# Graph attention over 128 graphs: x for the transposes is loaded one quarter a slot instead of four quarters every fourth slot

**Trace summary.** The page is one execution under the profiler, slowest core; times in us unless marked ns, Lnnn a source line. Parts: engine busy times, 40 slices in busy tenths (PEclk is TensorE's granted clock), DMA queues, the critical chain, the costliest instruction groups (busy, mean ns, idle before and its releaser), DMA issues.

```text
span 1156.9 us, 26059 instructions
## 1 busy us (share of the span) xinstructions
PE 1107.2 (96%) x8070; PEld 1094.0 (95%) x8070; DVE 999.3 (86%) x3283; ACT 979.3 (85%) x2885; POOL 848.1 (73%) x1029
## 2 busy tenths in 40 slices
PE   3899999999999999999999999999999999999985
PEld 3799999999999999999999999999999999999985
DVE  6689898899889988898888898888888899899883
ACT  4689898888888888889888889888888899889973
POOL 1577877877777777777777777777777777777773
PEclk9999999999999999999999999999999999999996
DMA  9266666566666566666566666466565666665542
GB/s 201 71 160 177 167 168 157 150 176 165 164 165 163 144 176 159 172 169 162 144 168 162 173 165 166 132 175 162 154 157 155 160 171 166 168 179 139 147 130 76
DMA packets 218267, 182.56 MB, mean 158 GB/s; under 512 B 101776, under 2 KB 201744, under 8 KB 218128
## 3 DMA queue, kind: packets, MB, share of 16 engines
q1 hardware_dynamic: 216784, 180.69, 59.5%
q10 hardware_dynamic: 1344, 0.20, 0.1%
HBM read 105.32 MB, written 75.50 MB: 156 GB/s over the span
## 4 chain that ended last, share of the span: by engine, by line
PE 56%; DMA 13%; DVE 9%; ACT 9%; issue 5%; POOL 4%; SPq 3%; POOLq 0%; DVEq 0%
DMA pt<-moved 7%; DMA moved<-turned 6%; PE b_ps L560 5%; PE b_ps L562 5%; PE b_ps L561 5%; PE o_ps L560 4%; PE o_ps L562 4%; PE o_ps L561 4%; ACT probs L336 3%; SPq L222 3%; ACT k_hi L355 3%; PE pc_ps L562 2%; PE a_ps L561 2%; PE c_ps L562 2%; PE pc_ps L560 2%
## 5 line engine op out<-in xcount | busy, mean ns | idle before, releaser
L287 POOL TENSOR_TENSOR probs<-probs,prob_inv 128x768 f32<-128x768 f32 x128 | 188.4, 1472 | 210.5 <-DVE prob_inv L511 210.5
L336 ACT ACTIVATE probs<-neg_scores,neg_max 128x128 f32<-128x128 f32 x768 | 301.2, 395 | 8.4 <-DVE neg_max L456 6.6
L266 POOL TENSOR_TENSOR pt_lo<-pt,pt_hi 128x768 fp32r<-128x768 f32 x128 | 235.3, 1838 | 7.4 <-ACT pt_hi L329 7.4
L456 DVE CUSTOM_DVE_ANT_0 neg_scores<-sc_ps,edge_bias 128x128 f32<-128x128 f32 x768 | 178.6, 282 | 5.2 <-PE sc_ps L562 1.2
L329 ACT CAST pt_hi<-pt 128x768 fp32r<-128x768 f32 x128 | 106.9, 835 | 61.8 <-DMA pt<-moved 60.9
L499 DVE TENSOR_TENSOR ctx_lo<-pc_ps,ctx_hi 64x384 fp32r<-64x384 f32 x256 | 142.1, 555 | 16.9 <-ACT ctx_hi L365 9.5
L250 POOL TENSOR_TENSOR xt_lo<-xt,xt_hi 128x384 fp32r<-128x384 f32 x128 | 130.9, 1023 | 31.7 <-ACT xt_hi L323 21.9
L560 PE MATMUL o_ps<-wf_hi,ctx_hi 128*128 128x384 f32 x384 | 135.0, 351 | 18.0 <-DVE ctx_lo L499 17.7
L365 ACT CAST ctx_hi<-pc_ps 64x384 fp32r<-64x384 f32 x256 | 121.4, 474 | 28.4 <-PE pc_ps L562 22.9
L336 ACT ACTIVATION_READ_ACCUMULATOR probs<-neg_scores,neg_max 128x1 f32 x768 | 144.9, 189 | 0.0
L560 PE MATMUL b_ps<-wv_hi,xt_hi 128*128 128x384 f32 x384 | 131.5, 342 | 6.8 <-DVE k_lo L489 6.7
(11 more groups left out here) (98 smaller groups left out, 3958.1 us busy)
## 6 DMA issues: line engine op xcount, KB each, us to landing
moved<-turned SPq DMA_DIRECT2D x512, 96.0 KB, 1.9
pt<-moved SPq DMA_DIRECT2D x128, 384.0 KB, 3.1
x_quad<-in_x_dram SPq DMA_DIRECT2D x128, 192.0 KB, 4.5
x_in<-in_x_dram SPq DMA_DIRECT2D x128, 192.0 KB, 3.2
out_dram<-normed SPq DMA_DIRECT2D x128, 192.0 KB, 2.4
adj_in<-in_adj_dram SPq DMA_DIRECT2D x128, 16.0 KB, 2.9
stage_q<-in_L_gnn_Wq_dram SPq DMA_DIRECT2D x4, 144.0 KB, 3.4
stage_k<-in_L_gnn_Wk_dram SPq DMA_DIRECT2D x4, 144.0 KB, 5.0
```

The lines of the kernel that those rows point to most:

```text
L266: nc.gpsimd.tensor_tensor(pt_lo[:, r, :].rearrange("k (h a j) -> k h a j", h=HEADS, a=QUADS), pt[:, r, :].rearrange("k (a h j) -> k h a j" ...
L287: nc.gpsimd.tensor_tensor(p, p, r, ALU.mult).then_inc(probs_done, 1)
L336: last = nc.scalar.activation(probs[:, s.half(0), cols], neg_scores[:, cols], ACT.Exp, scale=-1.0, bias=neg_max[:, s.half(0), h:h + 1], ac ...
L456: last = nc.vector.tensor_tensor_reduce(out=neg_scores[:, cols], in0=sc_ps[:, cols], in1=edge_bias[:, s.half(0), :], scale=-1.0, scalar=FL ...
```

**Old kernel.**

| | before |
|---|---|
| median of 3 runs | 1161.43 us (1156.4 to 1162.57) |
| the profiled execution | 1158.74 us, span 1156.9 us |
| TensorE busy | 1107.2 us (96%) |
| VectorE busy | 999.3 us (86%) |
| ScalarE busy | 979.3 us (85%) |
| GpSimd busy | 848.1 us (73%) |
| granted TensorE clock | 0.99 of full speed |
| moved by DMA | 182.56 MB, mean 158 GB/s |
| one DMA of `x_quad` | 192.0 KB, 128 of them |

**Task.**

```python
# B, S, H = 128, 128, 384; 6 heads of 64
q, k, v = heads(x @ Wq + bq), heads(x @ Wk + bk), heads(x @ Wv + bv)
scores = einsum('bhqd,bhkd->bhqk', q, k) / sqrt(64)
probs = softmax(scores + where(adj, 0.0, -9e15)[:, None], axis=-1)
ctx = einsum('bhqk,bhkd->bhqd', probs, v).transpose(0, 2, 1, 3).reshape(x.shape)
out = layernorm(x + ctx @ Wf + bf)          # eps 1e-5, no scale or shift
```

**Change tried.** The loads of `x_quad` leave the start of every fourth slot. Each slot now ends with the load of one quarter, issued behind the read back `pt`; the quarters of a group of four graphs are loaded in four slots in a row. The first of them is in slot 4g-9 for group g (before, all four were in slot 4g-8), the last in slot 4g-6; the transpose of the group's first graph is in slot 4g-5, as before. The wait for the buffer stands before the first quarter. The first two groups are loaded ahead of the slots as before.

```diff
+            def load_quad(group, quad):
+                four = x[LOAD * group:LOAD * (group + 1)].rearrange("g (f i) c -> i (g f) c", i=SIDE)
+                sp.dma_start(x_quad[SIDE * quad:SIDE * (quad + 1), group % 2],
+                             four[:, :, 96 * quad:96 * (quad + 1)]).then_inc(quads_loaded[group % 2], 16)
+
             def load_quads(group):
-                if group >= 2:
-                    sp.wait_ge(xt_done, LOAD * (group - 1))
-                four = x[LOAD * group:LOAD * (group + 1)].rearrange("g (f i) c -> i (g f) c", i=SIDE)
                 for quad in range(QUADS):
-                    sp.dma_start(x_quad[SIDE * quad:SIDE * (quad + 1), group % 2],
-                                 four[:, :, 96 * quad:96 * (quad + 1)]).then_inc(quads_loaded[group % 2], 16)
+                    load_quad(group, quad)
...
             def slot(s):
-                if (s.n + 8) % LOAD == 0 and s.has(8) and s.after(0):
-                    load_quads((s.n + 8) // LOAD)
                 if s.has(2):
...
                     sp.dma_start(pt[:, r, :], moved[r].rearrange("b i a n -> (b i) (a n)")).then_inc(pt_loaded[r], 16)
+                if s.after(-1) and (s.n + 9) // LOAD < GRAPHS // LOAD:
+                    group, quad = divmod(s.n + 9, LOAD)
+                    if quad == 0:
+                        sp.wait_ge(xt_done, LOAD * (group - 1))
+                    load_quad(group, quad)
```

**Predicted.** The prediction took TensorE to set the pace at 8.42 us a slot. Removing bursts (1.17 us) less the new wait (0.75 us), 30 times, gave 13 us less than 1161.4 us: 1149 us, range 1128 to 1170.

**Effect.** The edit cost 2.9% of the run time.

| | before | after |
|---|---|---|
| median | 1161.28 us (1156.4 to 1162.57, 4 runs) | 1194.82 us (1191.88 to 1197.08, 4 runs) |
| ratio | 1 | 1.0293, 95% interval 1.0271 to 1.0316 |
| span of the profiled execution | 1156.9 us | 1193.2 us |
| granted TensorE clock | 0.99 of full speed | 0.99 |
| ScalarE waits for `pt` | 60.9 us, 64 times | 78.5 us, 93 times |

The account below looks back on a forecast made before the run.

Parts of the forecast that it names:

- The new wait: VectorE's transpose of x waits 1.1 to 2.1 us every fourth slot for the last quarter; cost 0.4 to 1.4, taken 0.75 us.
- a fixed 0.7 us of a delay is absorbed: In the burst's slot, ScalarE's 1.86 us wait became 1.17 us of the slot, so about 0.7 us of any delay vanishes.
- The gain from the missing burst: The slot behind four loads of x takes 9.59 us against 8.42; removing 30 bursts saves 1.17 us each, about 35 us.
- The queues have about 5 us from the read back to the next write, so the round trip stays short: In every slot, 192 KB behind the read back fits the queues' gap, so the 1.17 us a burst goes.
- The way to the other side: Quarter lands 4.5 us or more after issue, delaying the next round trip: 1.7 us a group, 16 us more, 1177 us; slower 0.19.

**Why the prediction was wrong.**

The cause of the slowdown: the last of the four quarters of x is issued behind the read back of the probabilities, 2.5 us in the median before VectorE wants to transpose the data, and the data is there 4.0 to 4.6 us after its issue. VectorE waits 55.4 us in all (30 waits, one at the start), and since its program has the transpose ahead of the score maxima, the exponentials and the next write of the probabilities wait with it (ScalarE's wait for the score maxima went from 6.6 to 46.4 us). With every quarter one slot earlier and the traffic otherwise the same, the kernel took 1158.72 us (ratio 0.997) in place of 1194.82 us (1.0293). With the loads left where the change put them and only the transpose moved behind the score maxima, the transpose of the probabilities and the statistics, it took 1155.88 us (0.9941). Either way the loss is gone.

**The new wait: foreseen, sized low.** The prediction said that the last quarter lands too late and costs 0.4 to 1.4 us a group of four graphs, from a wait of 1.1 to 2.1 us (by its own rows 607.7 - 605.53 = 2.2 us at the long end) of which 0.7 us is absorbed. Measured are 1.85 us for a wait and (1.0293 - 0.997) x 1161 / 30 = 1.25 us for its cost (1.1 to 1.4 us by the ends of the intervals), so 0.6 us is absorbed. Both ranges held for the mean. The value put into the sum, 0.75 us, was taken from their short end, because only one quarter lies behind the read back. That argument failed. The quarter lands behind the read back, not beside it: in one slot of the changed kernel the read back `pt` was issued at 586.63 us and in at 590.5, the quarter issued at 587.01 and in at 591.6, and in all 29 slots in which VectorE waited the quarter was in 0.9 to 1.6 us after `pt`. From the issue to the start of the waiting transpose it took between 3.99 and 4.61 us. The kernel before had shown landings of its quarters with a median of 4.5 us, and the short end of 3.4 us was its fastest.

That a fixed 0.7 us of a delay is absorbed was an assumption too. With the quarter issued about 1 us later still, the wait was 2.5 us and the ratio 1.0414: it then costs (1.0414 - 0.997) x 1161 / 30 = 1.72 us, and 0.8 us is absorbed. In both kernels about two thirds of the wait reach the end.

The Trainium skill, page "DMA: Bandwidth & Descriptors", section "Queues, rings and completion order", says that on each DMA engine descriptors are consumed in the order of the ring. The traces are in line with this: behind the 384 KB of the read back the quarter took 4.0 us in the median, ahead of it 2.8 us. The same page, section "Anatomy of one DMA — SWDGE (gpsimd) path", gives for GpSimd's path a fixed 2.0 us plus bytes / 436 GB/s. An estimate from it for 192 KB is 2.45 us; SyncE's path, on which the quarters go, measured 2.8 us ahead of the read back and 4.0 us in line behind it.

**The gain from the missing burst: missed, and this turned the sign.** The prediction took 9.59 - 8.42 = 1.17 us for each of 30 bursts of four loads. With all loads of x_quad in the slots left out the kernel took 1150.84 us, ratio 0.9903: the bursts together cost about 1%, or (1 - 0.9903) x 1161 / 30 = 0.38 us each (0.5 us by the far end of the interval). The 1.17 us came from one stretch. Elsewhere in the same trace the same burst costs nothing (timeline of SyncE in the kernel before):

```profile
162.79 2.02 SPq L191 DMA_DIRECT2D x_quad<-in_x_dram  x4
...
167.68 1.76 SPq L222 DMA_DIRECT2D moved<-turned  x4
...
176.10 1.77 SPq L222 DMA_DIRECT2D moved<-turned  x4
...
184.65 1.77 SPq L222 DMA_DIRECT2D moved<-turned  x4
```

The slots behind this burst last 8.42 and 8.55 us, about the two lengths between which undisturbed slots alternate. Over 26 groups in the middle of the trace of the kernel before, the slot that can be late, from one transpose of the probabilities to the next, has a mean of 8.91 us and a longest of 9.59 us. Without the loads the same slot has a mean of 8.55 us, so a burst costs it 0.36 us, near the 0.38 us from the times. The figure used was the longest one, set against the shorter of the two ordinary lengths.

With the wait at its measured 1.25 us and the gain at the predicted 1.17 us, the kernel would have been 30 x 0.08 = 2 us slower, close to equal; with the wait at the predicted 0.75 us and the gain at the measured 0.12 us (below), it would have been 30 x 0.63 = 19 us slower.

**"The queues have about 5 us from the read back to the next write, so the round trip stays short": missed.** With one quarter behind each read back but none late, the read back took 3.4 us in the median, against 3.1 us before the change, and ScalarE still waited 63.6 us for it, against 60.9 us before and 34.9 us without any of these loads. So most of the burst's small cost stayed, spread over the slots: of the 0.38 us a group, (1 - 0.997) x 1161 / 30 = 0.12 us was won (0.05 to 0.19 us by the interval).

**The sum.** Predicted: -1.17 + 0.75 = -0.42 us a group, 13 us faster. Measured: -0.12 + 1.25 = +1.13 us a group, 34 us slower. Both terms are taken against the kernel with the quarters one slot earlier, which drops out of the sum; that it meets the measured 1194.82 - 1161.28 = 33.5 us is therefore no proof of how it is shared out between them. The way to the other side that the prediction named had the right mechanism, a late quarter that also delays the next round trip, and came to 1177 us with 1.7 us a group for the wait and the full 1.17 us still given back. It asked for landings of 4.5 us or more; most quarters landed sooner and the wait cost less, and the kernel was slower than 1177 us only because almost nothing was given back.

What stays open: why a quarter issued right behind the read back lengthens it. The same loads ahead of it did not (3.1 us in the median, and ScalarE waited 35.0 us for it). Whether it is the short packets of a quarter (leaving out 120 quarters left out 63360 of the 101776 packets under 512 B) or something else in it was not separated.

**What to carry to other kernels.**

Before a load is moved later, take the time of its landing in its new place, behind what it will stand in line with, and set it against the start of its consumer; then look at what stands behind that consumer in the engine's program. Price what a change removes over all its occurrences, not in the stretch where it shows best: here one stretch gave 35 us for something that is worth about 11 us. If an issuing engine waits for its own writes to land before it reads them back, that gap is a place for another load: there the same quarters, in the same slots, took 1149.89 us (ratio 0.9899, 0.9873 to 0.9925), as little as the kernel that leaves all of them out (0.9903).

**What the runs showed of the hardware.**

- A DMA of 192 KB issued between the writes of the probabilities and their read back slowed neither: the read back left 3.3 us in the median after the first write, as before the change, and landed in 3.1 us in the median, against 3.0 us with no such load at all.
- The same 192 KB issued 0.38 us behind the read back slowed the transfer ahead of it: 3.3 us for the change, 3.4 us with the quarters one slot earlier. With `x_in`, also 192 KB, in that place and the quarter about 1 us later, the read back took 3.0 us, as it did with no quarter at all. So the bytes behind it are not the whole reason; the traces don't tell which property of the quarter is.
- A wait of 1.85 us on VectorE, at 86% busy before, cost 1.25 us at the end, and a wait of 2.5 us cost 1.72 us. The next slot made up part of it: it lasted 7.80 us in the median in place of 8.4 to 8.5 us.
